# A two-layer vision tower: the second attention's scores at another place and turn in TensorE's order

## What was changed

On all engines `AT_ATT1` and `AT_ROUTE` are lower by one, so that every step of the second attention from the scores on, and every step of the routing, works on its tile one turn sooner. In TensorE's list `S7` stands between `pv7` and `tq`, and no longer behind `T6`.

```diff
-AT_CHOICE, AT_ATT0, AT_FFN, AT_QKV, AT_ATT1, AT_ROUTE = 4, 13, 23, 34, 38, 43
+AT_CHOICE, AT_ATT0, AT_FFN, AT_QKV, AT_ATT1, AT_ROUTE = 4, 13, 23, 34, 37, 42
...
-            sweep((patch_bias, 0, 1), (tr1, 0), (sums, 0, 1), (T6, AT_QKV + 1), (S7, AT_ATT1 + 1),
+            sweep((patch_bias, 0, 1), (tr1, 0), (sums, 0, 1), (T6, AT_QKV + 1),
                   (lambda t: project(t, oT7, wp, op7_ps, "oT7", "h7", "op7", "v6",
                                      passed(AT_ATT1 + 5 + t, AT_QKV + 2)), AT_ATT1 + 5),
...
-                  (pv7, AT_ATT1 + 4), (tq, AT_QKV + 3), (whole(G9), AT_ROUTE + 2), (whole(gathers), AT_ROUTE + 3),
+                  (pv7, AT_ATT1 + 4), (S7, AT_ATT1 + 1), (tq, AT_QKV + 3), (whole(G9), AT_ROUTE + 2), (whole(gathers), AT_ROUTE + 3),
                   (qkv, AT_QKV + 2))
```

## The program it belongs to

```python
h = h + _L1_attn_ref(_layernorm(h, axis=-1), ...)

def _L1_attn_ref(x, Wq, bq, Wk, bk, Wv, bv, Wp, bp):
    ...
    q = split_heads(x @ Wq + bq)
    k = split_heads(x @ Wk + bk)
    v = split_heads(x @ Wv + bv)
    ...
    q = apply_rope(q, cos, sin)
    k = apply_rope(k, cos, sin)
    att = jnp.einsum('bhqd,bhkd->bhqk', q, k) * (1.0 / math.sqrt(HS))
    causal = jnp.tril(jnp.ones((Tx, Tx), bool))
    att = jnp.where(causal[None, None, :, :], att, jnp.float32(-10000000000.0))
    att = jax.nn.softmax(att, axis=-1)
    y = jnp.einsum('bhqk,bhkd->bhqd', att, v)
    y = y.transpose(0, 2, 1, 3).reshape(Bx, Tx, Cx)
    return y @ Wp + bp
```

## Where the time went without the edit

| | before |
|---|---|
| median of 3 runs | 361.64 us (360.45 to 364.94) |
| profiled execution: its own time | 361.5 us |
| its span | 359.7 us |
| mean granted TensorE clock | 0.947 of full speed |
| PE busy | 314.7 us (87%) |
| DVE (VectorE) busy | 242.9 us (68%) |
| ACT (ScalarE) busy | 144.2 us (40%) |
| POOL (GpSimd) busy | 172.8 us (48%) |
| chain that ended last | PE 50%, DVE 29%, POOL 8%, issue 8%, ACT 3% |

### One profiled run, no edit

The page is one execution under the profiler, slowest core; times in us unless marked ns, Lnnn a source line. Parts: engine busy times, 40 slices in busy tenths (PEclk is TensorE's granted clock), DMA queues, the critical chain, the costliest instruction groups (busy, mean ns, idle before and its releaser), DMA issues.

```text
span 359.7 us, 7350 instructions
## 1 busy us (share of the span) xinstructions
PE 314.7 (87%) x2653; PEld 250.4 (70%) x2653; DVE 242.9 (68%) x635; ACT 144.2 (40%) x372; POOL 172.8 (48%) x281
## 2 busy tenths in 40 slices
PE   8897998988799979888778999999999986669885
PEld 8675886867587757788768565677777864437673
DVE  3967799389956879786576546666666699574811
ACT  3234675422343346344123345565655741110220
POOL 0588867187423357331423433777666863302001
PEclk9998999889899999999899999999999997857999
DMA  7999400000120000000000012011111110541000
GB/s 226 280 300 235 121 3 2 14 0 2 32 87 2 1 2 3 0 2 1 3 0 2 13 51 67 14 38 40 41 40 41 53 39 27 166 157 34 0 2 11
DMA packets 16985, 19.30 MB, mean 54 GB/s; under 512 B 4457, under 2 KB 14263, under 8 KB 16950
## 3 DMA queue, kind: packets, MB, share of 16 engines
q1 hardware_dynamic: 16854, 18.64, 18.3%
q0 software_dynamic: 96, 0.20, 0.2%
HBM read 16.25 MB, written 2.56 MB: 52 GB/s over the span
## 4 chain that ended last, share of the span: by engine, by line
PE 50%; DVE 29%; POOL 8%; issue 8%; ACT 3%; DMA 1%; SPq 0%; DVEq 0%; POOLq 0%; ACTq 0%
PE ps L1413 6%; PE ps L1439 4%; PE ps L1385 4%; PE ps L1479 4%; DVE hhi L780 3%; PE ps L1344 3%; PE ps L1416 3%; PE ps L1133 3%; PE ps L1316 2%; PE ps L1457 2%; POOL rs L478 2%; PE ps L1181 2%; PE ps L1267 2%; PE ps L1284 2%; PE ps L1143 2%
## 5 line engine op out<-in xcount | busy, mean ns | idle before, releaser
L477 POOL TENSOR_SCALAR rs<-mv 111x1 f32<-111x1 f32 x66 | 17.5, 265 | 96.7 <-DVE mv L615 80.2
L478 POOL TENSOR_TENSOR rs<-rs,mhalf 111x1 f32<-111x1 f32 x66 | 38.4, 582 | 5.5
L1181 PE MATMUL ps<-folded,arena_a 128*111 128x256 f32 x132 | 32.1, 395 | 0.0
L1385 PE MATMUL ps<-w2q,hhi 128*111 128x256 f32 x88 | 22.7, 294 | 9.5 <-DVE h L762 7.8
L762 DVE TENSOR_TENSOR h<-ps,h 111x256 f32<-111x256 f32 x33 | 13.8, 419 | 22.6 <-PE ps L1385 12.4
L1181 PEld LDWEIGHTS ps<-folded,arena_a 128*111 128x111 f32 x132 | 23.4, 184 | 5.0
L544 POOL TENSOR_TENSOR h<-h,row 111x256 f32<-111x256 f32 x33 | 25.3, 769 | 0.0
L567 POOL TENSOR_TENSOR arena_a<-arena_a 111x512 f32<-111x512 f32 x11 | 13.9, 1267 | 22.3 <-DVE arena_a L793 22.3
L1373 PE MATMUL ps<-xhi,w1q 128*128 128x224 f32 (+1 forms) x96 | 23.6, 289 | 0.5 <-issue 0.5
L1385 PEld LDWEIGHTS ps<-w2q,hhi 128*111 128x111 f32 x88 | 15.7, 178 | 10.9 <-DVE hlo L781 10.9
L790 DVE TENSOR_TENSOR arena_a<-ps,cst 111x512 f32<-111x512 f32 x11 | 7.6, 692 | 22.8 <-PE ps L1416 22.8
(11 more groups left out here) (240 smaller groups left out, 836.1 us busy)
## 6 DMA issues: line engine op xcount, KB each, us to landing
arena_a<-in_patches SPq DMA_DIRECT2D x10, 336.0 KB, 9.4
wide<-v_hbm SPq DMA_DIRECT2D x22, 96.0 KB
v_hbm<-v SPq DMA_DIRECT2D x11, 96.0 KB, 1.7
wide<-in_W1T SPq DMA_DIRECT2D x1, 1024.0 KB, 11.6
wide<-in_W2T SPq DMA_DIRECT2D x1, 1024.0 KB, 15.0
wide<-in_w1f SPq DMA_DIRECT2D x1, 1024.0 KB, 5.1
wide<-in_w2f SPq DMA_DIRECT2D x1, 1024.0 KB, 8.3
out<-h SPq DMA_DIRECT2D x10, 96.0 KB
```

Of the source, the lines that this page charges most:

```text
L477: l(g.tensor_scalar(rs[:, t, 0:1], mv[:, t, 1:2], LN_EPS, None, ALU.add))
L478: l(g.tensor_tensor(rs[:, t, 1:2], rs[:, t, 0:1], mhalf[0:R, :], ALU.pow), shift)
L1181: last = m_.matmul(ps[0:R, 2 + t % 2, 0:D], pT[:, t % 2, c, 0:R], gW[:, c, :], start=(c == 0), stop=(c == PC - 1))
L1385: last = m_.matmul(ps[0:R, 3, 0:D], x[:, q, f % 2, t % 2, 0:R], w2q[:, f, :], start=(f == 0 and x is hhi), stop=(f == FC - 1 and x is hlo))
```

## Expected

TensorE was taken to bound the kernel through the second attention, at 8.60 us a turn; +2.2, +3.7 and +2.5, less about 1, made +7.4 us in all, forecasting 369.0 us, range 364.5 to 372.0.

## Timing with the edit

Run time went up by 8.2%.

| | before | after |
|---|---|---|
| median | 363.29 us (360.45 to 366.43, 4 runs) | 392.27 us (389.14 to 394.72, 4 runs) |
| ratio, 95% interval | | 1.082 [1.069, 1.095] |
| profiled execution: its own time | 361.5 us | 389.14 us |
| its span | 359.7 us | 387.3 us |
| mean granted TensorE clock | 0.947 | 0.924 |

The kernel is 8.2% slower. Some executions of a kernel run longer at a lower clock; the ratios leave them out, the medians do not. The other engines do the same work in about the same busy time; TensorE takes 9.7 us more for as many instructions (2653), at a lower granted clock, and the rest of the 27.6 us by which the span grew, 17.9 us, is its waiting.

A forecast was written before the change was run, and what follows sets the result against it.

The forecast's parts named there:

- work that moves ahead of the last scores: On TensorE, one more projection, transposes and values before the last scores, 2.7 us less about 0.4 idle: +2.2 us.
- ScalarE's copies no longer covered: Probability transposes wait for ScalarE's copy: about 0.4 us in six or seven full turns, 1.3 without a projection: +3.7.
- less 1: In the first turns, the scores newly fill about 1 us of waits for the rotated queries, taken off the sum.
- third term: Second-attention loop from transpose through late scores and VectorE, 9.8 to 10.3 us against 8.6, in three turns: +2.5 us.
- a shorter pipeline gives nothing back: From the last scores on VectorE leads the chain; the turn saved at the end brings no gain.

## Looking back

### Why the prediction was right in direction and wrong in size

Forecast was 369.0 us (364.5 to 372.0), by three terms: work that moves ahead of the last scores (+2.2), ScalarE's copies no longer covered (+3.7), and a loop through VectorE to the next turn's first transpose (+2.5), less 1. Measured were 392.27 us against 363.29.

**The main cause.** VectorE works its list in order, and the softmax's maximum stands ahead of the residual, the statistics and the sum. With the scores moved behind projection, transposes and values, VectorE stood 50.9 us at that maximum in the second attention, against 11.7 before, and what is listed behind it came late, the residual though its own input was there. When the maximum was taken one turn later and the scores left where the change put them, the ratio fell from 1.082 [1.069, 1.095] to 1.029 [1.017, 1.040]: about two thirds of the loss, by the middles of these intervals; TensorE's busy time was back at 315.4 us, from 324.4. The Trainium skill, "PSUM — Partial Sum Buffer", section "Engine vs sequencer instructions", says that the queues of ScalarE, VectorE and GpSimd are strictly first in, first out; the trace agrees, with a residual that ran at 274.25 us although its projection had ended at 268.5.

**The step that failed** is the third term, the loop through VectorE, put at 2.5 us in three turns and led only to the next turn's first transpose. Its stretch from scores to normalised rows was right (4.19 us forecast, 4.18 measured), and its 1.65 us to ScalarE's copy, where the rows it names give 1.44, was near enough (in a full turn of the changed kernel 1.60 us from the first transpose to those of the probabilities); but in the changed kernel TensorE's matmuls waited nowhere for those rows. Such waits appear where the residual was moved ahead of the maximum: three, 1.8 us in all. Two other ways led from the late maximum back to TensorE, and both were left out:

- Through the residual to the queries and keys of the same turn, since the projection's sum and the new values share a PSUM bank, and the program waits for it 2.3 us ahead of the values, before the bias product: five waits of 1.7 us, 8.6 in all. A full turn became 11.0 us, and more where the clock fell, against a loop of 9.8 to 10.3 us that was to hold in three turns.
- Through sum and statistics to GpSimd, whose scaling of the probabilities stands behind an inverse root and a bias row in its own list: five waits, 8.5 us in all, three of them in the early turns (4.3 us) and two with the last tiles.

Moving the residual ahead of the maximum, alone, gave 393.16 us; moving the scaling ahead, alone, 391.90; both, 381.34. So neither way alone explains the loss. With the residual moved, late turns fell from 11.0 to 9.5 us, but TensorE's busy time rose from 324.4 to 334.8 us at a lower granted clock (0.895 against 0.924); how far each way hides behind the other, and how far the clock took the gain back, was not separated.

**The clock** was left out too. TensorE was granted full speed through nine turns of the second attention before, and 0.93 on the mean after. In a turn with a wait of 2.16 us it was granted 0.50 behind that wait, from 233.3 to 239.7 us, which is the level of 1.2 GHz and not that of 2.4: there the 24 products of the scores took 3.23 us instead of 1.72. Over the whole kernel TensorE took 9.7 us more for the same instructions, of the 27.6 us by which the span grew. The Trainium skill, "TensorE: Matmul & The Clock Gate", section "Part 1: The HAM clock gate (the "warmup" mystery)", says that the slow clock is the default and that activity releases it; the trace agrees in that each of the three slow stretches in these turns began behind a wait (2.16, 1.72 and 1.72 us), though three more waits of 1.72 us were followed by the full clock. What the lower clock cost by itself was not isolated by a run.

**What held.** That a shorter pipeline gives nothing back, as far as it was shown: with all later steps one turn sooner and the scores in their old place the kernel took 364.66 us against 365.13, ratio 0.999 [0.993, 1.005]. That the waits for the rotated queries shrink by about 1 us: from 2.2 to 1.2. And that ScalarE's copies become uncovered, forecast at about 0.4 us a turn and 1.3 in the turn without a projection: with the maximum taken later, where the queue on VectorE is out of the way, a full turn was 9.15 us against 8.60, a little more than forecast, as the projection too waits, 0.32 us, for the copy of the new values; in the turn without a projection the wait was 1.39 us. That kernel's 2.9% [1.7, 4.0] leaves room for the first two terms, the work ahead of the last scores and the uncovered copies, which made 1.6% of 363 us; it has a 4.8 us wait of its own, so it does not prove their size.

The loss came from the place of the scores and not from the turn: the place alone took 400.71 us, ratio 1.097 [1.091, 1.104]. That the direction came out as forecast owes something to luck: the loop that was to bring the third part did not bind, and others did.

### What to carry to other kernels

Before a step is moved later on one engine, look at which step of another engine's list waits for it, and at everything that stands behind that step: all of it is delayed, also what has nothing to do with the moved step. Follow each of those outputs back to the first engine, through shared buffers and through the lists of third engines, not only the one that looks nearest; and do not count on a gain from cutting one loop before looking for a second that stands behind it. Here the step that came late was better read a turn later than waited for at the head of a queue.

### What the runs showed of the hardware

In the nine turns of the second attention the changed kernel lost the full clock three times, each time behind a wait of TensorE: it was granted 0.50 from 233.3 to 239.7 us, behind a wait of 2.16 us that followed one of 1.68 a turn before, 0.64 from 262.6 to 267.3 and 0.63 from 296.8 to 301.2, behind waits of 1.72 us each. At 0.50 the products of the scores took 3.23 us instead of 1.72. Three other waits of 1.72 us were followed by the full clock, so the length of a single wait does not settle it here. Where the clock fell, a wait was paid for twice, once while it lasted and once in the work behind it.
